# Input statistics two batches ahead in a fused decoder layer, with their store and rstd moved on SyncE and GpSimd

## What was changed

VectorE makes the input statistics of batch b + 2, not b + 1, at the start of step b; those of batch 3 come at the end of step 1, behind `att_norm`. GpSimd makes the rstd of batch b + 2 between the normalisation of `xz` and `low_ahead(0)`; the rstd of the second layernorm goes from between the two `low_ahead` to behind both. SyncE stores the statistics inside the batch before, to a slot of their own in DRAM. ScalarE makes the second head's high part ahead of QY's evictions. VectorE makes the first tile of `z_lo` ahead of `kv_mask`. Some last batches are taken out of the loops.

```diff
@@ -74,7 +74,7 @@
         kpad_d = nc.dram_tensor("kpad_d", (CH, KPAD + 1), F32).ap()
         kpad_hl_d = nc.dram_tensor("kpad_hl_d", (2, CH, KPAD + 1), F32).ap()
         prod_hl_d = nc.dram_tensor("prod_hl_d", (2, len(HALVES), P, DC * B * NPAIR), F32).ap()
-        stat_d = nc.dram_tensor("stat_d", (S, 2), F32).ap()
+        stat_d = nc.dram_tensor("stat_d", (B, TPB, P, 2), F32).ap()
         xs_d = nc.dram_tensor("xs_d", (B * S + SLOT, D + NE), F32).ap()
 
         PS = ctx.enter_context(nc.psum_tensor("PS", [P, 8, 512], F32))
@@ -303,6 +303,8 @@
                         load_context(sp, WHOLE[j], j)
                     else:
                         ahead_context(n + AHEAD + j, j)
+                if not last:
+                    store_stats(b + 1)
                 sp.wait_ge(ahead, made + AHEAD_LOW[0])
                 store_half(1, n, ahead_prod[0], lo_out)
                 sp.wait_ge(ahead_hi, n + 2)
@@ -314,14 +316,18 @@
                     for k in range(2):
                         load_toeplitz(sp, WHOLE[k], k)
 
+            def store_stats(b):
+                sp.wait_ge(rss[0], b + TPB)
+                sp.dma_start(stat_d[bass.ds(b, 1)].rearrange("o t p j -> p (o t) j"), mv[0][:]).then_inc(stat_out, 16)
+
             def turned_batch(b):
                 sp.wait_ge(xT_lo, TPB * b)
                 sp.dma_start(xz[:], xT[bass.ds(b, 1)].rearrange("o p c s -> p (o c) s")).then_inc(xt_mr_in, 16)
-                sp.wait_ge(rss[0], b + TPB)
-                sp.dma_start(stat_d.rearrange("(t p) j -> p t j", p=P), mv[0][:]).then_inc(stat_out, 16)
                 sp.wait_ge(stat_out, 16 * (b - (DIRECT - 1)))
-                sp.dma_start(mr, bass.AP(tensor=stat_d.tensor, offset=0, ap=[[0, P], [2 * P, TPB], [1, 2 * P]])).then_inc(xt_mr_in, 16)
-
+                sp.dma_start(mr, stat_d[bass.ds(b, 1)].rearrange("o t p j -> o t (p j)").broadcast_to([P, TPB, 2 * P])
+                             ).then_inc(xt_mr_in, 16)
+
+            store_stats(DIRECT)
             with sp.Fori(DIRECT, B - 1) as b:
                 turned_batch(b)
                 ahead_batch(b)
@@ -393,8 +399,7 @@
 
             wait_apart(pool, kpad_out, 16 * KPADS)
             wait_apart(pool, w_lo, W_PARTS)
-            with pool.Fori(DIRECT - 1, B - 1) as b:
-                rstd(pool, 0, b + 1, mv[0][:, :, 1])
+            def ahead_and_norm(b, last=False):
                 s = b - (DIRECT - 1)
                 products_ahead(0, s)
                 products_ahead(1, s)
@@ -408,9 +413,16 @@
                     wait_apart(pool, z_done, 2 * TPB * (b - 1) + t + 1)
                     nc.gpsimd.tensor_tensor(part, part, mean_rstd[:, t:t + 1, :, 1].broadcast_to([P, DC, P]),
                                             ALU.mult).then_inc(z_done, 1)
+                if not last:
+                    rstd(pool, 0, b + 2, mv[0][:, :, 1])
                 low_ahead(0, s)
+                low_ahead(1, s)
                 rstd(pool, 1, b - 1)
-                low_ahead(1, s)
+
+            rstd(pool, 0, DIRECT, mv[0][:, :, 1])
+            with pool.Fori(DIRECT - 1, B - 2) as b:
+                ahead_and_norm(b)
+            ahead_and_norm(B - 2, last=True)
             wait_apart(pool, lo_out, 16 * len(HALVES))
             products(pool, 0)
             pool.wait_ge(qp_done, B)
@@ -494,9 +506,9 @@
                     x_hi(b + 1)
                 elif not last:
                     z_hi(b + 1)
+                    high_ahead(b, 1)
                     if not (isinstance(b, int) and b < 2):
                         qy_evac(b - 2)
-                    high_ahead(b, 1)
                 if first:
                     split_hi(3)
 
@@ -541,6 +553,8 @@
                         wait_apart(dve, x1_done, TPB * b + t + 1)
                     dve.bn_stats(stt[ln][:, t], X[:, TPB * b + t]).then_inc(bn[ln], 1)
                     wait_apart(dve, bn[ln], TPB * b + t + 1)
+                    if ln == 0 and t == 0 and not (isinstance(b, int) and b <= DIRECT):
+                        wait_apart(dve, stat_out, b * 16 - 16 * DIRECT)
                     dve.bn_aggr(mv[ln][:, t], stt[ln][:, t]).then_inc(mvs[ln], 1)
 
             def ln_norm_first(t):
@@ -561,8 +575,8 @@
                     dve.tensor_tensor(xTl[:, :, t * P:(t + 1) * P], PS[:, 6 + t].rearrange("p (c n) -> p c n", c=DC),
                                       xTh[:, :, t * P:(t + 1) * P].bitcast(F32), ALU.subtract).then_inc(xT_lo, 1)
 
-            def z_lo(b):
-                for t in range(TPB):
+            def z_lo(b, tiles):
+                for t in tiles:
                     dve.wait_ge(xT_hi, TPB * b + t + 1)
                     dve.tensor_tensor(xTl[:, :, t * P:(t + 1) * P], xz[:, :, t * P:(t + 1) * P],
                                       xTh[:, :, t * P:(t + 1) * P].bitcast(F32), ALU.subtract).then_inc(xT_lo, 1)
@@ -643,8 +657,10 @@
                     k_phi(b)
                     qp(b)
                 else:
-                    if not last:
+                    if isinstance(b, int) and b < DIRECT:
                         ln_stats(0, b + 1)
+                    elif not (isinstance(b, int) and b > B - 3):
+                        ln_stats(0, b + 2)
                     if not (isinstance(b, int) and b < 2):
                         ln_norm(1, b - 2)
                     qp(b)
@@ -661,9 +677,11 @@
                     ln_norm(0, b + 1)
                 if not first:
                     x_add(b - 1, tiles=range(TPB) if last else (0,))
+                if not first and not last:
+                    z_lo(b + 1, tiles=(0,))
                 kv_mask(b)
                 if not first and not last:
-                    z_lo(b + 1)
+                    z_lo(b + 1, tiles=(1,))
                     x_add(b - 1, tiles=(1,))
                 if isinstance(b, int) and b < DIRECT - 1:
                     x_lo(b + 1)
@@ -673,6 +691,8 @@
                 if not first:
                     ln_stats(1, b - 1)
                 att_norm(b)
+                if isinstance(b, int) and b == DIRECT - 1:
+                    ln_stats(0, b + 2)
                 if last:
                     ln_norm(1, b - 1)
 
@@ -714,8 +734,9 @@
             dve.wait_ge(memsets, 3)
             step(0, first=True)
             step(1)
-            with dve.Fori(2, B - 1) as b:
+            with dve.Fori(2, B - 2) as b:
                 step(b)
+            step(B - 2)
             step(B - 1, last=True)
             a_lo(B - 1, bank=4)
             for t in range(TPB):
```

## The computation

```python
x = x + attention(layernorm(x))                    # linear attention, elu(q)+1 and elu(k)+1, 16 heads
x = x + long_convolution(ctx, ctx, layernorm(x))   # products of context channels, convolved per head (32)
x = x + mixture_of_experts(layernorm(x))           # 16 experts, top 4, and a shared one
```

## Baseline

| what | value |
|---|---|
| time, median of 3 runs | 855.72 us (855.05 to 856.32) |
| the profiled execution, its own time | 851.62 us |
| its span | 849.7 us |
| granted TensorE clock, mean | 0.997 |
| PE busy | 829.0 us (98%) |
| DVE, ACT, POOL busy | 551.2 (65%), 391.3 (46%), 509.3 us (60%) |
| chain that ended last: PE, DMA, DVE, issue, POOL | 69%, 9%, 8%, 5%, 5% |
| of it the store of the statistics, and their load into `Tz` (`mr`) | 3% and 3% |

### Its profile

One profiled execution on the slowest core, in us unless ns is written; L12 is line 12 of the kernel. 1 busy time (PEld: TensorE's weight loads), 2 busy tenths in 40 slices (PEclk: granted clock), 3 DMA queues, 4 the chain that ended last, 5 costly groups with the idle time before them and its releaser, 6 DMA issues.

```text
span 849.7 us, 14678 instructions
## 1 busy us (share of the span) xinstructions
PE 829.0 (98%) x4466; PEld 703.9 (83%) x4466; DVE 551.2 (65%) x849; ACT 391.3 (46%) x624; POOL 509.3 (60%) x516
## 2 busy tenths in 40 slices
PE   8999999999999999999999999999999999999995
PEld 7888888889878888888887788888888888888884
DVE  6686867685757888998769775444555444555431
ACT  6333433343223444443652345556555556555552
POOL 2377787877158678774521435666656666656644
PEclk9999999999999999999999999999999999999998
DMA  8534343344019998850211496899988899999866
GB/s 288 201 121 135 114 150 125 131 135 147 26 38 277 296 326 265 250 163 21 91 48 28 152 338 152 208 206 193 193 211 215 200 210 193 190 206 220 204 117 87
DMA packets 70569, 145.90 MB, mean 172 GB/s; under 512 B 11776, under 2 KB 23552, under 8 KB 70528
## 3 DMA queue, kind: packets, MB, share of 16 engines
q1 hardware_dynamic: 53504, 104.90, 38.1%
q0 software_dynamic: 17024, 40.48, 25.9%
HBM read 100.37 MB, written 44.99 MB: 171 GB/s over the span
## 4 chain that ended last, share of the span: by engine, by line
PE 69%; DMA 9%; DVE 8%; issue 5%; POOL 5%; SPq 3%; ACT 1%; POOLq 0%; DVEq 0%; ACTq 0%
PE PS L226 17%; PE PS L228 17%; PE PS L227 17%; PE PS L239 9%; PE PS L1811 4%; DMA stat_d<-mean_var 3%; DMA Tz<-stat_d 3%; DVE QY L1204 2%; POOL prod L392 2%; DMA prod_hl_d<-prod 1%; POOL QY L392 1%; DMA dsk<-in_dskip 1%; SPq L278 1%; PE PS L744 1%; POOL xn L409 1%
## 5 line engine op out<-in xcount | busy, mean ns | idle before, releaser
L226 PE MATMUL PS<-QY_rounded,wh 128*128 128x512 f32 (+1 forms) x376 | 153.1, 407 | 0.0
L228 PE MATMUL PS<-QY_rounded,wl 128*128 128x512 f32 (+1 forms) x376 | 145.7, 387 | 0.0
L1526 POOL DMA_INDIRECT out_y<-QY,idy x72 | 114.5, 1590 | 44.5 <-ACT QY L1620 33.2
L227 PE MATMUL PS<-QY_rounded,wh 128*128 128x512 f32 (+1 forms) x312 | 120.0, 385 | 0.0
L2082 DVE TENSOR_TENSOR hTl<-hh,hTh 128x512 fp32r<-128x512 f32 (+1 forms) x39 | 27.5, 704 | 107.6 <-ACT hTh L1601 107.6
L1503 POOL DMA_INDIRECT xg<-xs_d,idx x64 | 77.2, 1206 | 28.8 <-POOL idx L1499 13.7
L228 PEld LDWEIGHTS PS<-QY_rounded,wl 128*128 128x128 f32 x376 | 70.6, 188 | 15.1
L226 PEld LDWEIGHTS PS<-QY_rounded,wh 128*128 128x128 f32 x376 | 71.0, 189 | 11.0
L1090 POOL TENSOR_TENSOR term<-Y,Q 128x768 f32<-128x768 f32 x32 | 59.7, 1865 | 31.2 <-PE PS L239 9.7
L1620 ACT ACTIVATE QY<-PS,WPOS 128x512 f32<-128x512 f32 x76 | 52.4, 690 | 55.0 <-PE PS L228 55.0
L2064 DVE TENSOR_TENSOR wl<-ws,wh 128x1024 fp32r<-128x1024 f32 x57 | 69.8, 1225 | 9.6 <-ACT wh L1609 9.5
(11 more groups left out here) (255 smaller groups left out, 2117.7 us busy)
## 6 DMA issues: line engine op xcount, KB each, us to landing
ws<-in_gu_w SPq DMA_DIRECT2D x38, 512.0 KB, 5.3
prod_hl_d<-QY SPq DMA_DIRECT2D x18, 576.0 KB, 3.6
ws<-in_dn_w SPq DMA_DIRECT2D x19, 512.0 KB, 6.5
C<-in_ctx SPq DMA_DIRECT2D x32, 256.0 KB, 5.6
odd_high<-prod_hl_d SPq DMA_DIRECT2D x12, 576.0 KB, 5.9
odd_low<-prod_hl_d SPq DMA_DIRECT2D x12, 576.0 KB, 5.9
Tz<-kpad_d SPq DMA_DIRECT2D x20, 256.0 KB, 5.5
xs_d<-xn SPq DMA_DIRECT2D x16, 256.0 KB, 2.2
```

Of the source, the lines that this page charges most:

```text
L226: pe.matmul(out_, lh, rh, start=first, stop=False)
L227: pe.matmul(out_, lh, rl, start=False, stop=False)
L228: return pe.matmul(out_, ll, rh, start=False, stop=last)
L1526: nc.gpsimd.indirect_dma_start(out=out, out_offset=bass.IndirectOffsetOnAxis(ap=idy[:, t:t + 1], axis=0), in_=yo[:, t], in_offset=None, co ...
```

## Timing with the edit

Change in run time: +1.3%.

The change makes the kernel slower: 864.13 us (median of 6, 863.61 to 864.94) against 854.66 us (median of 6, 850.78 to 856.32), a ratio of 1.0131 with a 95% interval of 1.0112 to 1.0149 (the two medians alone give 1.011). The spans of the two profiled executions differ by more, 862.0 against 849.7 us, since the one of before is near the fast end of its runs.

What follows compares the result with a forecast made beforehand. The prediction took TensorE to bound the attention stage. With 8.5 us lost, mainly to a first-round stall, and 1.5 won, it summed 855.7 + 7.0 to about 862.8 us, range 858.5 to 867.0.

Steps and rivals of the forecast that it cites:

- What bounds the stage: Attention stage: TensorE bounds it, busy 27.67 of 27.86 us per batch; the statistics' store and reload chain only just keeps pace.
- The gain: TensorE's 2.2 us wait for VectorE's second x_add mostly goes, through split z_lo and earlier xz: 1.5 us won.
- The new wait: GpSimd's first round: waiting for batch 3's statistics delays low_ahead(0) 9.3 us; TensorE stalls some 8 us before step 2's oproj.
- 8.5 lost: Loss in the forecast sum; TensorE's stall was put at some 8 us, late kv_mask at up to 1 us.
- kv_mask behind a z_lo that is late: Step 1, where z is still late: z_lo ahead of kv_mask may add up to 1 us.
- The total: Whole kernel: 8.5 us lost and 1.5 won, 855.7 + 7.0, about 862.8 us; slower by over 0.2% given 0.83.
- Given back later: Later batches: statistics ready in time, GpSimd (busy 21.82 of 27.86 us) catches up, but packed TensorE can't win the stall back.

## Looking back

### Why the prediction was right in direction and in the wait that it named, and short in its size

**The main cause.** The kernel got 1.3% slower (ratio 1.0131) because of one step at the seam where the new order begins. VectorE makes the statistics of batch 3 only behind att_norm(1), and they end at 65.49 us; GpSimd now needs them in the middle of its first round and idles 8.60 us, so that low_ahead(0) starts 10.5 us later than before; the rstd of the second layernorm, now behind low_ahead(1), holds VectorE up for 6.62 us in the same step. TensorE, which had 1.1 us of slack there, stands still for 9.8 us. From the start of kv (its matmuls of keys and values) in step 1 to that in step 2 it took 39.63 us instead of 26.59, 13.0 us more. With the statistics made some 9 us earlier and nothing else changed the kernel took 858.86 us, a ratio of 1.0033. With that, the rstd at its old place in the first round alone, and z_lo behind kv_mask in that step, it took 855.30 against 855.03 us: the loss could no longer be told from noise (ratio 1.0000, 0.9983 to 1.0017), though 1.9 us of the step's 13.0 were left in its profile. The statistics alone brought 6.6 of the 13.0 us, the rstd alone 3.4.

**What bounds the stage.** The prediction said that TensorE does, and that the chain through the store of the statistics only keeps pace with it. This held. The change took DMA from 9% to 1% of the chain, and the later steps, from kv of step 2 to kv of step 7, became 1.2 us shorter out of 144.

**The gain.** 1.5 us was taken, from TensorE's 2.2 us of waits for the second x_add. Those waits went. Between the milestones 1.2 us of it is seen in the profile of the changed kernel (142.76 against 143.99 us from step 2 to step 7), and only 0.4 to 0.5 in three kernels that differ from it in the first round alone (143.51 to 143.63 us). The term was a little too large.

**The new wait.** It was forecast where it came: low_ahead(0) near 65.5 us (66.68 measured), with a stall ahead of oproj in step 2. Its size is the step that missed. "8.5 lost" covered a stall of some 8 us and part of the delay of kv_mask; the step lost 13.0 us:

- The stall was 9.8 us, not 8. The prediction had aTl, for which TensorE waits, end near 85 us, behind GpSimd's next products and ScalarE's work on them. It ended at 87.76. Some 1.1 of these 2.8 us came in where the chain begins: the statistics ended at 65.49 us, where the prediction took over 64.40 from the kernel before. The rest came in on VectorE: the second layernorm's rstd ended at 77.46, and ln_norm, qp, k_bias, k_min and x_bias stood between it and aTl. The prediction had seen that VectorE waits for this rstd, and had not added up what stands behind it.
- The clock was left out. Behind the 9.8 us in which TensorE did nothing, the granted clock was 0.54 over the next 4.96 us, and 12 matmuls took 4.96 us where they took 2.72 before: 2.2 us more. The Trainium skill ("TensorE: Matmul & The Clock Gate", Part 1) says that the throttled state is the default and activity releases it; the rows agree, with starts 0.43 us apart behind the hole and 0.23 us apart later.
- kv_mask behind a z_lo that is late in this one step moved att of step 1 by 0.8 us more than kv. The prediction named it, at up to 1 us, and its 8.5 leaves room for about half of that.

**The total.** 862.8 us was forecast (855.7 + 7.0 is 862.7), 864.1 was measured. That it lies nearer than the 4.5 us by which the term was short is luck, and comes from the base: 855.7 us was the median of the first three runs of before, its six runs have 854.66, and the execution whose trace gave the milestones took 851.62. The forecast change was 7.0 us; the medians differ by 9.5 and the two profiled spans by 12.3. Where the slower executions of the kernel before lose their 3 us, no trace shows.

**Given back later.** The prediction said that GpSimd catches up and the stall is not won back. Both held: from 155 us on GpSimd was again ahead, with waits of 1.9 to 4.5 us for VectorE's statistics, and the later steps gave 1.2 us back. What it did not see, and the change has right, is that in the new order the rstd is better behind low_ahead(1) from the second round on: with it back between the two in all rounds the later steps took 152.19 us instead of 142.76, and with it back in the first round only 143.51. The traces suggest why, and no run separates it: GpSimd then waits for VectorE, and its work on xz falls beside VectorE's k_min and x_bias, which get longer.

### What to carry to other kernels

When a stage is moved one round ahead, look at the first round by itself: what the steady state finds ready has there to be made, and whoever makes it works in its own order. An engine that is 98% busy gains next to nothing from slack on the others (here 0.4 to 1.2 us of 144), yet can pay for a one-time stall in full, and then for its clock as well (here 9.8 and 2.2 us). An order that is right in the loop can be wrong in the round that starts it. Here that round, written out by itself with an order of its own, took the loss away; it did not make the kernel faster than before.

### What the runs showed of the hardware

VectorE's operations on SBUF get much longer beside GpSimd's subtraction and multiplication of xz. The pair of k_phi took 1.28 us at 75.71 in the kernel before, while GpSimd waited for its load (idle from 75.53 to 79.91), and 3.52 us in the changed kernel beside the multiplication (87.66 to 90.66 us); x_bias took 1.28 us in a quiet stretch and, in the kernel with early statistics and the rstd back in all rounds, 3.50 beside the multiplication. The pairs that read one operand from PSUM, v_bias and aTl, stayed at 1.27 to 1.29 us in every kernel. The Trainium skill ("SBUF — State Buffer", section "SBUF: two separate sides") says that the two engines share a pair of ports as an exclusive lock, which VectorE takes for an operation with two SBUF inputs against a GpSimd operation that reads SBUF; the rows agree.

k_min, with one input in SBUF, slowed even more: 3.02 us beside the subtraction in that same kernel, and 0.75 in the changed kernel while GpSimd stood idle, less than x_bias on as many elements right behind it:

```profile
224.66 0.75 DVE L594 TENSOR_SCALAR kE<-kt 128x512 f32<-128x512 f32 x2
225.33 1.28 DVE L643 TENSOR_TENSOR X<-X,ob 128x512 f32<-128x512 f32 x2
```

That page of the Trainium skill names operations in a 2-port mode beside those with two inputs; the 0.75 us fit such a mode, and no run here shows it outright.

TensorE's clock fell in two situations. Behind the 9.8 us without work the starts were 0.43 us apart (0.54 granted). In two of the eight profiles it also fell with TensorE busy throughout, behind the same 24 matmuls of 32 columns (the router's): with the rstd back in the first round only, 400 to 405 us had 0.75, and with it back in all rounds 415 to 420 us had 0.66. In the other six the stretch kept 1.00.

The time of the kernel before is less steady than that of the change: 850.78 to 856.32 us over six runs, against 863.61 to 864.94, and 852.72 to 859.88 beside the later kernels. The mean granted clock was 0.997 and 0.996 in two of its fastest executions (851.62 and 852.72 us) and 0.991 in the slowest (859.88). Where the clock fell in the slow ones, no trace shows.
